# Two-layer graph network on eight cores: a merged start-up program with eight adjacency slots, and every mask of the first attention on GpSimd

## Chip, cores, metric

One Trainium2 chip, all eight cores. Every core runs the same program on its own permutation of the 4096 nodes. The metric is the device time in microseconds (us) of the slowest core.

## What is computed

`x` is 4096 x 128 in float32 and `adj` is a 4096 x 4096 int32 matrix of zeros and ones. Four blocks follow each other, each fed by a layer norm and added back to `x`: a graph attention with scalar logits, a mixture of experts, a two-head graph attention, and a causal self-attention with experts. The change touches the first norm and the first attention only:

```
def _layernorm(x, axis=-1, eps=1e-05): return (x - mean) / sqrt(var + eps)

h = inlayer2 @ W.T + b
f1 = h @ w1 + b1
f2 = h @ w2 + b2
logits = f1[:, None] + f2[None, :]
coefs = softmax(leaky_relu(logits, 0.01) + (-1e9 where adj <= 0), axis=-1)
x = x + coefs @ layernorm(x)
```

## The kernel before

**Names.** `P` = 128, `NT` = 32 tiles of 128 nodes, `CW` = 512 columns in a chunk, `NC` = 8 chunks, `CT` = 4 tiles in a chunk, `QN` = 16 pairs of tiles. A unit `u` is one tile of 128 neighbours against one chunk of 512 queries, so the first attention has 256 units.

**Order of the programs.** A `nc.Block()` is one program on all five engine queues, and all queues meet at its end. Four programs run up to the first counts. `stage_constants` (L99) reads `X` with one DMA, waits for it on SP, and makes the identity matrices on GpSimd. `stage_layernorm` (L120), called from L222, does its statistics (L145) and a chain of small operations on VectorE, one square root on ScalarE (L168), and normalises the 32 tiles on VectorE (L162) into `g.V`; beside that SP issues the small weights (L212 to L217), `in2T` (2 MB, L218) and the first four adjacency reads. The program of `stage_gat_vectors` (L225) multiplies weights (L239, L241), gets `f1` and `f2` with 32 products of `in2T` (L246), converts 14 adjacency pairs to masks in bfloat16 (L566, 0 or -2^60), spreads the extremes of `f2` (L251), works out a grid and the step code of 64 thresholds (L291), converts the last two pairs, and sums `V` (L257) and the code (L262) on TensorE, copied out by L296 and L298. `stage_gat` (L303) then holds everything else of the first attention in one program.

**Adjacency reads and masks.** Pair `n` is one DMA of 512 KB (L559) into one of `GAT_SLOTS` = 4 slots. Slot n % 4 is free once pair n - 4 has been converted by `to_mask` (L566) on VectorE. `g.masks` has room for two chunks.

**The first attention.** For each chunk TensorE counts neighbours at or over each threshold (L480), VectorE picks a stabiliser from the counts (`choose`, L391 to L400), TensorE spreads it into rows (L493) and ScalarE copies one of them (L461). Then comes a ring over the units: VectorE makes the logits (L409), GpSimd adds the mask in place (L370), ScalarE takes the exponential (L469), TensorE multiplies by `g.V` (L512). The ring `gat_logits` has `LS` = 8 slots and `gat_probs` has 6. On VectorE the ring's work alternates with the conversion of the next chunk's masks: two logits, one conversion of a pair. Once a chunk, VectorE also runs `choose`, `alone_out` (L424), `finish` (L429, L433) and four statistics (L96). The order of all this on each queue comes from `chunk_plan`: each piece of work has a due time in units, and the sorted list is walked by every engine.

**Who masks.** `DVE_MASKS` = 16: units 15, 31, 47, ... (16 of the 256) get their mask added by VectorE (L417) and not by GpSimd, due 3 units after their logits:

```
def on_dve(u):
    return u % DVE_MASKS == DVE_MASKS - 1
plan += [(j - LEAD, "logit", c, j), (j - LEAD + 3.0, "mask", c, j), (j, "exp", c, j), (j + LAG, "values", c, j)]
```

Of the kernel before, what the change touches and what calls it, by code (L numbers as in the profile page):

```python
# [41 lines left out]
DVE_MASKS = 16  # L42
# [54 lines left out]


def stage_constants(k, x):  # L99

    nc = k.nc
    x_in, zeroed, made = k.sem("x_in"), k.sem("const_zeroed"), k.sem("const_made")
    with nc.Block() as block:
        @block.sync
        def _(sp):
            sp.dma_start(k.X[:], x.rearrange("(t p) f -> p t f", p=P)).then_inc(x_in, 16)
            sp.wait_ge(x_in, 16)

        @block.gpsimd
        def _(pool):  # L110
            pool.memset(k.ones[:], 1.0).then_inc(made, 1)
            for m in (k.ident, k.identb):
                pool.memset(m[:], 0.0).then_inc(zeroed, 1)
            pool.wait_ge(zeroed, 2)
            for m, fill in ((k.ident, 1.0), (k.identb, 1.0)):
                pool.affine_select(out=m[:], in_=m[:], compare_op=ALU.not_equal, fill=fill, base=0,
                                   pattern=[[-1, P]], channel_multiplier=1).then_inc(made, 1)
# [69 lines left out]
def stage_gat_vectors(k, g, a):  # L187

    nc = k.nc
    with ExitStack() as ctx:  # L190
        in2T = k.sb(ctx, "in2T", [P, N], F32)
# [8 lines left out]
        negbig = k.sb(ctx, "gat_negbig", [P, P], BF16)  # L200
        pA = k.ps(ctx, "gat_pA", [P, 2])
# [5 lines left out]
        loaded, steps, prod, f_done = k.sem("gatv_loaded"), k.sem("gatv_steps"), k.sem("gatv_prod"), k.sem("gatv_f")  # L207
        a_done, ends, spread, summed = k.sem("gatv_a"), k.sem("gatv_ends"), k.sem("gatv_spread"), k.sem("gatv_sum")
        coded, totals, filled, done = k.sem("gatv_coded"), k.sem("gatv_totals"), k.sem("gatv_filled"), k.sem("gatv_done")

        def load(sp):
            sp.dma_start(W[:], a["W"]).then_inc(loaded, 16)  # L212
            for i, v in enumerate((a["w1"], a["w2"], a["b"])):
                sp.dma_start(cols[:, i:i + 1], v.rearrange("(p o) -> p o", o=1)).then_inc(loaded, 16)
            for i, v in enumerate((a["b1"], a["b2"])):
                sp.dma_start(cols[:, 3 + i:4 + i], v.rearrange("(o p) -> o p", o=1).broadcast_to([P, 1])).then_inc(loaded, 16)
            sp.dma_start(edge[:], a["bucket_edges"].rearrange("(o n) -> o n", o=1).broadcast_to([P, BUCKETS])).then_inc(loaded, 16)  # L217
            sp.dma_start(in2T[:], a["inlayer2T"]).then_inc(loaded, 16)  # L218
            for n in range(GAT_SLOTS):
                g.read_adj(sp, a["adjT"], n)  # L220

        stage_layernorm(k, "ln0", g.V[:, :, 0:D], load=load)  # L222
        QN = NT // GAT_PAIR
        EARLY = 14
        with nc.Block() as block:  # L225
            @block.sync
            def _(sp):
                for n in range(GAT_SLOTS, QN):
                    g.read_adj(sp, a["adjT"], n)

            @block.gpsimd
            def _(pool):
                pool.memset(g.V[:, :, D:D + 1], 1.0).then_inc(filled, 1)
                pool.memset(negbig[:], -BIG).then_inc(filled, 1)

            @block.tensor
            def _(pe):
                pe.wait_ge(loaded, 16 * 8)
# [6 lines left out]
                for t in range(NT):  # L245
                    mm = nc.tensor.matmul(pf[:, t], in2T[:, t * P:(t + 1) * P], Ac[:], start=(t == 0), stop=True, skip_group_check=True)  # L246
                mm.then_inc(f_done, 1)

                pe.wait_ge(ends, 2)
# [6 lines left out]
                for t in range(NT):  # L256
                    mm = nc.tensor.matmul(pS[:], k.ones[:], g.V[:, t, :], start=(t == 0), stop=(t == NT - 1))  # L257
                mm.then_inc(summed, 1)

# [3 lines left out]
                mm.then_inc(totals, 1)  # L263

            @block.vector
            def _(dve):
                ch = Chain(dve, steps)
                dve.wait_ge(prod, 1)
                dve.tensor_copy(Ac[:], pA[:]).then_inc(a_done, 1)
                ch.link(dve.tensor_tensor(kap[:], pk[:], cols[:, 3:5], ALU.add))  # L270
                for n in range(EARLY):
# [8 lines left out]
                dve.tensor_scalar(g.f2s[:, 1], f2, 1 - SLOPE, None, ALU.mult).then_inc(done, 1)  # L280
                dve.wait_ge(spread, 1)
# [8 lines left out]
                ch.link(dve.tensor_scalar(place[:], f2, low, inv[:, 1:2], ALU.subtract, ALU.mult))  # L290
                dve.tensor_tensor(g.code[:], place[:].unsqueeze(2).broadcast_to([P, NT, BUCKETS]),  # L291
                                  edge[:].unsqueeze(1).broadcast_to([P, NT, BUCKETS]), ALU.is_ge).then_inc(coded, 1)
                for n in range(EARLY, QN):
                    g.to_mask(dve, n)
                dve.wait_ge(summed, 1)
                dve.tensor_copy(g.sumV[:], pS[:]).then_inc(done, 1)  # L296
                dve.wait_ge(totals, 1)
                dve.tensor_copy(g.none[:], pT[:]).then_inc(done, 1)  # L298


def stage_gat(k, g, adjT):
# [12 lines left out]
    with ExitStack() as ctx:  # L314
# [9 lines left out]
        pc = k.ps(ctx, "gat_pc", [P, CT, BUCKETS])  # L324
# [4 lines left out]
        converted, counted, chosen, spread = g.converted, k.sem("gat_counted"), k.sem("gat_chosen"), k.sem("gat_spread")  # L329
        rows_in, alone_in, steps, rsteps = k.sem("gat_rows_in"), k.sem("gat_alone_in"), k.sem("gat_steps"), k.sem("gat_rsteps")  # L330
        logits, masked_pool, masked_dve = k.sem("gat_logits_done"), k.sem("gat_masked_pool"), k.sem("gat_masked_dve")
        probs, used, out_done, out_moved = k.sem("gat_probs_done"), k.sem("gat_probs_used"), k.sem("gat_out"), k.sem("gat_out_moved")

        def on_dve(u):

            return u % DVE_MASKS == DVE_MASKS - 1

        def dve_masks(u):

            return u // DVE_MASKS  # L340

        def chunk_plan(c):

            plan = []
            for j in range(NT):
                plan += [(j - LEAD, "logit", c, j), (j - LEAD + 3.0, "mask", c, j), (j, "exp", c, j), (j + LAG, "values", c, j)]
            plan += [(NT - 1 + LAG + 0.3, "finish", c, 0)]
            plan += [(NT - 1 + LAG + STATS, "stats", c, 0)]
            for q in range(QN):
                plan += [(q * PJ - 42.5, "convert", c, q), (q * PJ - 42.5 + AHEAD + 0.5, "count", c, q)]  # L350
            plan += [(-9.5, "choose", c, 0), (-3.6, "spread", c, 0), (-3.9, "rows", c, 0), (0.2, "alone", c, 0), (-2.2, "alone_out", c, 0)]
            return [(at_ + c * NT, *rest) for at_, *rest in plan]
# [4 lines left out]
        with nc.Block() as block:  # L357
# [5 lines left out]
            @block.gpsimd  # L363
            def _(pool):
                for u in range(U):
                    c, j = divmod(u, NT)
                    if not on_dve(u):
                        pool.wait_ge(logits, u + 1)
                        pool.wait_ge(converted, c * QN + j // PJ + 1)
                        pool.tensor_tensor(L[:, u % LS], L[:, u % LS], NM[:, c % 2, j], ALU.add).then_inc(masked_pool, 1)  # L370

            @block.vector
            def _(dve):
                def convert(c, q):
# [3 lines left out]
                    if c >= 2:  # L378
                        last = (c - 2) * NT + (q + 1) * PJ
                        dve.wait_ge(masked_pool, last - dve_masks(last))  # L380
# [31 lines left out]
                def mask(c, j):  # L412

                    u = c * NT + j
                    if on_dve(u):
                        dve.wait_ge(logits, u + 1)
                        dve.tensor_tensor(L[:, u % LS], L[:, u % LS], NM[:, c % 2, j], ALU.add).then_inc(masked_dve, 1)  # L417

# [17 lines left out]
                for what, c, i in plan:  # L436
                    if what == "logit":
                        logit(c, i)
                    elif what == "mask":
                        mask(c, i)  # L440
# [13 lines left out]
            def _(act):  # L454
                for what, c, j in plan:
# [6 lines left out]
                    elif what == "exp":  # L462
                        if on_dve(u):
                            act.wait_ge(masked_dve, dve_masks(u) + 1)
                        else:
                            act.wait_ge(masked_pool, u + 1 - dve_masks(u))
# [5 lines left out]
            def _(pe):  # L472
                def count(c, q):

                    pe.wait_ge(converted, c * QN + q + 1)
                    if q == 0 and c >= 1:
                        pe.wait_ge(chosen, 3 * c)
                    for j in range(q * PJ, (q + 1) * PJ):
                        for t in range(CT):
                            mm = nc.tensor.matmul(pc[:, t], NM[:, c % 2, j, t * P:(t + 1) * P], g.code[:, j],  # L480
                                                  start=(j == 0 and t == 0), stop=(j == NT - 1), skip_group_check=True)
                    mm.then_inc(counted, 1)

# [40 lines left out]
                for what, c, i in plan:  # L524
                    if what == "count":
                        count(c, i)
# [10 lines left out]
class Gat:  # L537


    def __init__(self, k, ctx):  # L540
# [9 lines left out]
        self.adj_in = [k.sem(f"gat_adj_in{s}") for s in range(GAT_SLOTS)]  # L550
        self.converted = k.sem("gat_converted")

    def read_adj(self, sp, adjT, n):

        c, q = divmod(n, NT // GAT_PAIR)
        slot = n % GAT_SLOTS
        if n >= GAT_SLOTS:
            sp.wait_ge(self.converted, n + 1 - GAT_SLOTS)
        sp.dma_start(self.adj[:, slot], adjT[c, :, q * GAT_PAIR:(q + 1) * GAT_PAIR]).then_inc(self.adj_in[slot], 16)  # L559

    def to_mask(self, dve, n):

        c, q = divmod(n, NT // GAT_PAIR)
        slot = n % GAT_SLOTS
# [1581 lines left out]
```

## Time and profile before

| | |
|---|---|
| median of 3 runs | 1869.13 us (1868.25 to 1874.34) |
| profiled execution | 1872.08 us, span of its slowest core (core 5) 1869.9 us |
| the other cores' spans | 1853.2 to 1868.8 us |
| first mask of the first attention (core 5) | 80.74 us |
| last product of the first attention (core 5) | 448.8 us |
| busy shares over the span | TensorE 87%, VectorE 78%, ScalarE 60%, GpSimd 56% |

The table is read as follows: a span runs from a core's first to its last instruction; the time adds what lies around it, here 2.2 us. The shares are means over stages with different limits, so the stages that the change touches are read on their own. PE is TensorE's matmul, DVE VectorE, ACT ScalarE, POOL GpSimd, SP the queue that issues most DMAs; a "q" behind an engine is its sequencer.

### The profile page before, as it was taken

To read this page: it belongs to the slowest core of one execution; us is meant where nothing else is said; L and a number is where in the kernel's file an instruction comes from. 1 tells how busy PE (TensorE), PEld (TensorE's weight loads), DVE (VectorE), ACT (ScalarE), POOL (GpSimd) and SP (SyncE) were. 2 spreads that over 40 slices of the span, in tenths; PEclk is the share of its full clock that TensorE was granted. 3 is DMA by queue.
4 is the path that set the end of the run, shared out by engine and by line. 5 is a ranking of instruction groups with operands and counts; after the bars stand their busy time and mean duration, and the time that the engine had idled before them with its cause. 6 is when DMAs were issued, how large, how long until landed. Compare 5 with 4: busy or idle time off the path is not lost. (4 is left out here: it accounts for less than half of the span.)

```text
span 1869.9 us, 36639 instructions; the slowest of 8 cores (1853.2 to 1869.9 us)
## 1 busy us (share of the span) xinstructions
PE 1633.3 (87%) x13628; PEld 1035.2 (55%) x13628; DVE 1467.8 (78%) x2772; ACT 1115.6 (60%) x1903; POOL 1055.5 (56%) x877
## 2 busy tenths in 40 slices
PE   2698888888997999899999999999997789999982
PEld 2688888887544444444444444444554356666661
DVE  4699999996677877788888878888523788888865
ACT  0155444455585577687878778778885444444441
POOL 0298888885442077555555555555562366666660
PEclk9999999998798999899999999999998899999995
DMA  6655666521222013232323232323000400000000
GB/s 192 222 167 177 181 180 175 177 68 23 68 91 64 1 57 114 80 102 79 103 69 111 70 98 74 110 72 103 13 1 28 111 1 1 1 2 1 1 1 10
DMA packets 49960, 149.66 MB, mean 80 GB/s; under 512 B 10197, under 2 KB 14357, under 8 KB 49654
## 3 DMA queue, kind: packets, MB, share of 16 engines
q1 hardware_dynamic: 49206, 145.75, 25.7%
q8 instruction: 107, 1.75, 0.4%
q0 software_dynamic: 576, 1.57, 0.3%
q14 instruction: 71, 0.58, 0.1%
HBM read 141.86 MB, written 0.26 MB: 76 GB/s over the span
## 5 line engine op out<-in xcount | busy, mean ns | idle before, releaser
L1097 POOL TENSOR_TENSOR ga_probs_lo<-ga_probs,ga_probs_hi 128x512 f16<-128x512 f32 x363 | 446.2, 1231 | 370.9 <-ACT ga_probs_hi L1259 364.2
L370 POOL TENSOR_TENSOR gat_logits<-gat_logits,gat_nm 128x512 f32<-128x512 f32 x240 | 315.0, 1346 | 96.7 <-DVE gat_logits L409 96.7
L1255 ACT ACTIVATE ga_probs<-ga_pt 128x512 f32<-128x512 f32 x512 | 300.2, 586 | 112.1 <-PE ga_pt L1351 110.5
L1259 ACT ACTIVATE ga_probs_hi<-ga_probs 128x512 f16<-128x512 f32 x512 | 323.4, 632 | 47.8 <-ACT ga_probs L1255 1.5
L1116 DVE CUSTOM_DVE_ANT_0 ga_junk<-ga_pm,ga_nm 128x1024 bf16<-128x1024 f32 x256 | 311.6, 1217 | 45.8 <-PE ga_pm L1304 41.4
L512 PE MATMUL gat_po<-gat_V,gat_probs 128*128 128x129 f32 x2048 | 283.2, 290 | 33.9 <-ACT gat_probs L469 33.9
L469 ACT ACTIVATE gat_probs<-gat_logits,gat_f2s 128x512 f32<-128x512 f32 x256 | 181.6, 723 | 179.4 <-POOL gat_logits L370 130.8
L1653 POOL TENSOR_TENSOR sa_probs_lo<-sa_probs 128x1024 f16<-128x1024 f32 (+2 forms) x192 | 216.5, 1141 | 125.2 <-ACT sa_probs L1779 124.7
L512 PEld LDWEIGHTS gat_po<-gat_V,gat_probs 128*128 128x128 f32 x2048 | 252.8, 198 | 46.9 <-ACT gat_probs L469 42.3
L1779 ACT ACTIVATE sa_probs<-sa_pt 128x1024 f32<-128x1024 f32 (+15 forms) x256 | 159.8, 625 | 177.7 <-PE sa_pt L1724 176.2
L1351 PEld LDWEIGHTS ga_pt<-identb,ga_nm 128*128 128x128 bf16 x2048 | 160.1, 98 | 125.6 <-issue 5.7
L1351 PE MATMUL ga_pt<-identb,ga_nm 128*128 128x128 bf16 x2048 | 200.5, 220 | 0.0
L1346 PE MATMUL ga_pt<-ga_qA,ga_kA 128*128 128x512 f16 x512 | 198.3, 387 | 1.4 <-DVE ga_Z L1200 0.5
L1361 PE MATMUL ga_poA<-ga_probs_hi,ga_V 128*128 128x512 f16 x512 | 197.7, 386 | 1.6 <-ACT ga_probs_hi L1259 1.4
L1348 PE MATMUL ga_pt<-ga_qB,ga_kB 66*128 66x512 f16 x512 | 197.6, 386 | 0.0
L1176 DVE TENSOR_TENSOR ga_probs_lo<-ga_probs,ga_probs_hi 128x512 f16<-128x512 f32 x149 | 112.5, 756 | 90.2 <-ACT ga_probs_hi L1259 88.1
L409 DVE SCALAR_TENSOR_TENSOR gat_logits<-gat_pr,gat_f2s,gat_rows 128x512 f32<-128x512 f32 x256 | 179.5, 738 | 4.8 <-ACT gat_probs L469 3.8
L566 DVE TENSOR_SCALAR gat_nm<-gat_adj 128x1024 bf16<-128x1024 int32 x128 | 146.5, 1147 | 19.6 <-DMA gat_adj<-in_adjT 19.6
L1374 PE MATMUL ga_poB<-ga_probs_lo,ga_V 128*32 128x512 f16 x1024 | 140.0, 387 | 4.9 <-DVE ga_probs_lo L1176 4.9
L1376 PE MATMUL ga_poB<-ga_probs_lo,ga_V 128*1 128x512 f16 x512 | 137.4, 382 | 0.0
L1377 PE MATMUL ga_poB<-ga_probs_hi,ga_V 128*1 128x512 f16 x512 | 137.4, 382 | 0.0
L1796 DVE TENSOR_REDUCE sa_mx<-sa_pm 128x1 f32<-128x512 f32 x192 | 127.5, 687 | 10.8 <-PE sa_pm L1707 7.6
(347 smaller groups left out, 2927.4 us busy)
## 6 DMA issues: line engine op xcount, KB each, us to landing
gat_adj<-in_adjT SPq DMA_DIRECT2D x128, 512.0 KB, 3.8
ga_adj<-in_adj SPq DMA_DIRECT2D x128, 512.0 KB, 3.6
in2T<-in_inlayer2T SPq DMA_DIRECT2D x1, 2048.0 KB, 10.6
sa_KS<-sa_khi SPq DMA_DIRECT2D x16, 128.0 KB
sa_QS<-sa_qhi POOLq DMA_DIRECT2D x8, 128.0 KB, 3.9
sa_KS<-sa_klo SPq DMA_DIRECT2D x8, 128.0 KB
sa_causA<-in_causal_rows SPq DMA_DIRECT2D x1, 512.0 KB
sa_QS<-sa_qlo POOLq DMA_DIRECT2D x4, 128.0 KB, 4.6
```

The lines of the kernel that those rows point to most:

```text
L370: pool.tensor_tensor(L[:, u % LS], L[:, u % LS], NM[:, c % 2, j], ALU.add).then_inc(masked_pool, 1)
L469: nc.scalar.activation(Pr[:, u % PSL], L[:, u % LS], ACT.Exp, bias=g.f2s[:, 0, j:j + 1]).then_inc(probs, 1)
L512: mm = nc.tensor.matmul(po[:, c % 2, t, 0:D + 1], Pr[:, u % PSL, t * P:(t + 1) * P], g.V[:, j, :], start=(j == 0 and t % 2 == 0), stop=Fal ...
L1097: pool.tensor_tensor(Pl[:, n % HSL], Pr[:, n % PSL], Ph[:, n % HSL], ALU.subtract).then_inc(lows_pool, 1)
L1116: dve.tensor_tensor_reduce(junk[:], pm[:, i % 2], NM[c % 2][:, q // 4, keys], 1.0, -2 * BIG, ALU.add, ALU.max, mx[:, c % 2, h, q // 4, q % ...
L1255: nc.scalar.activation(Pr[:, n % PSL], pt[:, n % 2], ACT.Exp).then_inc(probs, 1)
L1259: nc.scalar.activation(Ph[:, n % HSL], Pr[:, n % PSL], ACT.Copy).then_inc(highs, 1)
L1346: nc.tensor.matmul(pt[:, n % 2], kA[:, h, j * P:(j + 1) * P], qA[:, h, queries], start=True, stop=False, skip_group_check=True)
L1348: nc.tensor.matmul(pt[:, n % 2], kB[0:KB, h, j * P:(j + 1) * P], qB[0:KB, h, queries], start=False, stop=False, skip_group_check=True)
L1351: mm = nc.tensor.matmul(pt[:, n % 2, t * P:(t + 1) * P], NM[c % 2][:, t, j * P:(j + 1) * P], k.identb[:], start=False, stop=(t == CT - 1), ...
L1361: nc.tensor.matmul(poA[:], V[:, j, h, 0:2 * DH], Ph[:, n % HSL], start=(j == 0), stop=(j == NT - 1), skip_group_check=True)
L1653: eng.tensor_tensor(Pl[:, u % PSL, :, o:OWN], Pr[:, u % PSL, :, o:OWN], high(u, o), ALU.subtract).then_inc(done, 1)
```

## The change

`stage_constants`, the call of `stage_layernorm` for the first norm, and `stage_gat_vectors` become one program, `stage_start`. Its SP queue issues the weights, `in2T` in two pieces, `X` in two pieces, and then all 16 adjacency pairs of chunk 0. Three small broadcasts (`b1`, `b2`, the bucket edges) move to GpSimd's queue, ahead of its constants. The 32 tiles are normalised on ScalarE with a scale and a shift instead of on VectorE. Eight slots stage the pairs in this program (four of them kept for `stage_gat`). The counts of chunk 0 move from `stage_gat` into the start, after the sum of the code and interleaved pair by pair with the sum of `V`. The copies of the two sums move from VectorE to ScalarE. In `stage_gat` the `mask` entries on VectorE go, and GpSimd adds all 256 masks.

```
-DVE_MASKS = 16
-def stage_constants(k, x):
...
+def stage_start(k, g, a):
...
+            def _(sp):
+                sp.dma_start(W[:], a["W"]).then_inc(loaded, 16)
+                for i, v in enumerate((a["w1"], a["w2"], a["b"])):
+                    sp.dma_start(cols[:, i:i + 1], v.rearrange("(p o) -> p o", o=1)).then_inc(loaded, 16)
+                for i in range(PIECES):
+                    piece = slice(i * PT * P, (i + 1) * PT * P)
+                    sp.dma_start(in2T[:, piece], a["inlayer2T"][:, piece]).then_inc(in2_in[i], 16)
+                for i in range(PIECES):
+                    sp.dma_start(k.X[:, i * PT:(i + 1) * PT], a["x"][i * PT * P:(i + 1) * PT * P].rearrange("(t p) f -> p t f", p=P)).then_inc(x_in[i], 16)
+                for n in range(QN):
+                    g.read_adj(sp, a["adjT"], n)
...
+                pe.wait_ge(coded, 1)
                 for t in range(NT):
                     mm = nc.tensor.matmul(pT[:], negbig[:], g.code[:, t], start=(t == 0), stop=(t == NT - 1))
                 mm.then_inc(totals, 1)
+                for q in range(QN):
+                    pe.wait_ge(y_done, (q + 1) * GAT_PAIR)
+                    for t in range(q * GAT_PAIR, (q + 1) * GAT_PAIR):
+                        mm = nc.tensor.matmul(pS[:], k.ones[:], g.V[:, t, :], start=(t == 0), stop=(t == NT - 1))
...
+                    g.count(pe, k, 0, q)
...
VectorE in stage_start, in order: copy of Ac, kap, 32 bn_stats (a wait for each piece of X), seven small ones,
masks 0 and 1, the Newton chain and the shift, masks 2 and 3, fcol and its extremes, masks 4 and 5,
the grid chain, masks 6 and 7, the code, masks 8 to 15
...
+            def _(act):
+                act.wait_ge(var_in, 1)
+                nc.scalar.activation(std, var, ACT.Sqrt).then_inc(std_out, 1)
+                act.wait_ge(shift_ok, 1)
+                for t in range(NT):
+                    nc.scalar.activation(g.V[:, t, 0:D], k.X[:, t], ACT.Identity, bias=shift[:, t:t + 1], scale=rstd[:, t:t + 1]).then_inc(y_done, 1)
...
-                    if not on_dve(u):
-                        pool.wait_ge(logits, u + 1)
-                        pool.wait_ge(converted, c * QN + j // PJ + 1)
-                        pool.tensor_tensor(L[:, u % LS], L[:, u % LS], NM[:, c % 2, j], ALU.add).then_inc(masked_pool, 1)
+                    pool.wait_ge(logits, u + 1)
+                    pool.wait_ge(converted, c * QN + j // PJ + 1)
+                    pool.tensor_tensor(L[:, u % LS], L[:, u % LS], NM[:, c % 2, j], ALU.add).then_inc(masked, 1)
...
-                        dve.tensor_tensor(L[:, u % LS], L[:, u % LS], NM[:, c % 2, j], ALU.add).then_inc(masked_dve, 1)
...
+        before = n + 1 - (GAT_SLOTS if n >= NT // GAT_PAIR + GAT_SLOTS else 2 * GAT_SLOTS)
+        if before > 0:
+            sp.wait_ge(self.converted, before)
```

## Rows read from the trace of the kernel before

**Rows 1.** Timeline of GpSimd: its first mask (start and length in us, idle before).

```profile
80.74 2.72 POOL L370 TENSOR_TENSOR gat_logits<-gat_logits,gat_nm 128x512 f32<-128x512 f32 x2 [47.63 <-DVE gat_logits L409]
```

**Rows 2.** Timeline of SP: its first DMA issues in the program of `stage_gat`.

```profile
68.92 1.28 SPq L559 DMA_DIRECT2D gat_adj<-in_adjT  x3
```

**Rows 3.** Timeline of VectorE, 14 to 73 us.

```profile
14.78 6.28 DVE L145 BATCH_NORM_STATS2 ln_bn<-X 128x6 f32<-128x128 f32 x32 [14.78 <-PEq L103]
...
24.27 8.29 DVE L162 TENSOR_SCALAR gat_V<-X,ln_st 128x128 f32<-128x128 f32 x32
...
56.94 0.22 DVE L274 TENSOR_TENSOR gat_fcol<-gat_pf,gat_kap 128x64 f32<-128x64 f32 x1
...
60.59 2.29 DVE L291 TENSOR_TENSOR gat_code<-gat_place,gat_edge 128x2048 bf16<-128x2048 f32 x1
...
72.67 0.69 DVE L566 TENSOR_SCALAR gat_nm<-gat_adj 128x1024 bf16<-128x1024 int32 x1 [4.01 <-DMA gat_adj<-in_adjT]
```

**Rows 4.** Timeline of TensorE, 34 to 73 us.

```profile
34.55 13.82 PE L246 MATMUL gat_pf<-gat_Ac,in2T 128*128 128x2 f32 x64 [0.25 <-DVE gat_Ac L269]
...
58.54 8.92 PE L257 MATMUL gat_pS<-gat_V,ones 128*128 128x129 f32 x64
...
68.98 3.89 PE L480 MATMUL gat_pc<-gat_code,gat_nm 128*128 128x64 bf16 x128 [0.58 <-PEq L225]
```

**Rows 5.** Windows of the ring: busy PE, PEld, DVE, ACT, POOL; PEclk, DMA share, GB/s.

```profile
160.00:200.00 40.00, 34.92 (x369) 32.97 (x368) 39.79 (x61) 18.42 (x27) 33.25 (x26) 1.00 0.60 182
...
400.00:445.00 45.00, 43.81 (x363) 40.71 (x363) 34.17 (x60) 28.00 (x41) 41.99 (x37) 1.00 0.00 1
```

**Rows 6.** Timeline of one conversion and the GpSimd masks around it.

```profile
228.25 1.16 POOL L370 TENSOR_TENSOR gat_logits<-gat_logits,gat_nm 128x512 f32<-128x512 f32 x1
...
228.52 1.44 DVE L566 TENSOR_SCALAR gat_nm<-gat_adj 128x1024 bf16<-128x1024 int32 x1
...
229.37 1.61 POOL L370 TENSOR_TENSOR gat_logits<-gat_logits,gat_nm 128x512 f32<-128x512 f32 x1
```

**Rows 7.** DMA issues: KB each, median us from issue to landing.

```profile
in2T<-in_inlayer2T SPq DMA_DIRECT2D x1, 2048.0 KB, 10.6
...
sa_QS<-sa_qhi POOLq DMA_DIRECT2D x8, 128.0 KB, 3.9
...
X<-in_x SPq DMA_DIRECT2D x1, 0.5 KB, 13.5
```

**Rows 8.** A window of the start, columns as in rows 5.

```profile
28.00:32.00 4.00, 0.00 (x0) 0.00 (x0) 4.00 (x17) 0.00 (x0) 0.00 (x0) 1.00 0.98 340
```

**Rows 9.** Group of ScalarE's 128x128 operations with a per-partition scale.

```profile
L837 ACT ACTIVATE moe_share<-moe_eb,moe_coef 128x128 f32<-128x128 f32 x128 | 40.4, 393 | 0.0
```

**Rows 10.** Line L257 alone: its matmuls and weight loads in 2 us.

```profile
60.00:62.00 2.00, 2.00 (x12) 2.00 (x11) 1.00 0.00 0
62.00:64.00 2.00, 2.00 (x20) 2.00 (x20) 1.00 0.00 0
```

**Rows 11.** Timeline around two of VectorE's own masks; last row GpSimd.

```profile
219.37 1.45 DVE L566 TENSOR_SCALAR gat_nm<-gat_adj 128x1024 bf16<-128x1024 int32 x1
...
222.06 1.20 DVE L566 TENSOR_SCALAR gat_nm<-gat_adj 128x1024 bf16<-128x1024 int32 x1
...
223.78 1.04 DVE L417 TENSOR_TENSOR gat_logits<-gat_logits,gat_nm 128x512 f32<-128x512 f32 x1
...
245.50 1.20 DVE L566 TENSOR_SCALAR gat_nm<-gat_adj 128x1024 bf16<-128x1024 int32 x1
246.62 1.64 DVE L417 TENSOR_TENSOR gat_logits<-gat_logits,gat_nm 128x512 f32<-128x512 f32 x1
...
251.95 1.44 DVE L566 TENSOR_SCALAR gat_nm<-gat_adj 128x1024 bf16<-128x1024 int32 x1
...
225.57 6.52 POOL L370 TENSOR_TENSOR gat_logits<-gat_logits,gat_nm 128x512 f32<-128x512 f32 x5 [1.29 <-DVE gat_logits L409]
```

**Rows 12.** Timeline early in the ring: two masks of GpSimd.

```profile
83.78 4.12 POOL L370 TENSOR_TENSOR gat_logits<-gat_logits,gat_nm 128x512 f32<-128x512 f32 x2 [0.32 <-DVE gat_logits L409]
```

More of the change, by code:

```diff
@@ L206, in stage_gat_vectors @@
         pT = k.ps(ctx, "gat_pT", [P, BUCKETS])
-        loaded, steps, prod, f_done = k.sem("gatv_loaded"), k.sem("gatv_steps"), k.sem("gatv_prod"), k.sem("gatv_f")
-        a_done, ends, spread, summed = k.sem("gatv_a"), k.sem("gatv_ends"), k.sem("gatv_spread"), k.sem("gatv_sum")
[L209 to L224, printed above, removed]
+        x_in = [k.sem(f"x_in{i}") for i in range(PIECES)]
+        in2_in = [k.sem(f"in2_in{i}") for i in range(PIECES)]
+        loaded, late = k.sem("gatv_loaded"), k.sem("gatv_late")
+        zeroed, made, filled = k.sem("const_zeroed"), k.sem("const_made"), k.sem("gatv_filled")
+        steps, prod, f_done, shift_ok = k.sem("gatv_steps"), k.sem("gatv_prod"), k.sem("gatv_f"), k.sem("gatv_shift")
+        a_done, ends, spread, summed = k.sem("gatv_a"), k.sem("gatv_ends"), k.sem("gatv_spread"), k.sem("gatv_sum")
+        coded, totals, done = k.sem("gatv_coded"), k.sem("gatv_totals"), k.sem("gatv_done")
+        stats, lsteps, var_in, std_out, y_done, turned, moved = k.norm_sems
+        k.norms += 1
+        mean, var, std, rstd, tmp, shift = (st[:, i] for i in range(6))
         with nc.Block() as block:
@@ L280, in _ @@
                 dve.tensor_scalar(g.f2s[:, 1], f2, 1 - SLOPE, None, ALU.mult).then_inc(done, 1)
+                for n in range(4, 6):
+                    g.to_mask(dve, n)
                 dve.wait_ge(spread, 1)
@@ L472, in _ @@
             def _(pe):
[L473 to L482, printed above, removed]
                 def spread_rows(c):
@@ L549, in __init__, with stage_first @@
         self.masks = k.sb(ctx, "gat_nm", [P, 2, NT, CW], BF16)
-        self.adj_in = [k.sem(f"gat_adj_in{s}") for s in range(GAT_SLOTS)]
-        self.converted = k.sem("gat_converted")
+        self.pc = k.ps(ctx, "gat_pc", [P, CT, BUCKETS])
+        self.adj_in = [k.sem(f"gat_adj_in{s}") for s in range(2 * GAT_SLOTS)]
+        self.converted, self.counted, self.chosen = k.sem("gat_converted"), k.sem("gat_counted"), k.sem("gat_chosen")
+    def stage_first(self, k, ctx):
+        more = k.sb(ctx, "gat_adj2", [P, GAT_SLOTS, GAT_PAIR, CW], I32)
+        self.staged = [self.adj[:, s] for s in range(GAT_SLOTS)] + [more[:, s] for s in range(GAT_SLOTS)]
@@ new lines, in count @@
+    def count(self, pe, k, c, q):
+        QN = NT // GAT_PAIR
+        pe.wait_ge(self.converted, c * QN + q + 1)
+        if q == 0 and c >= 1:
+            pe.wait_ge(self.chosen, 3 * c)
+        for j in range(q * GAT_PAIR, (q + 1) * GAT_PAIR):
+            for t in range(CT):
+                mm = k.nc.tensor.matmul(self.pc[:, t], self.masks[:, c % 2, j, t * P:(t + 1) * P], self.code[:, j],
+                                        start=(j == 0 and t == 0), stop=(j == NT - 1), skip_group_check=True)
+        mm.then_inc(self.counted, 1)
```

135 lines of the change are left out of this document (75 added, 60 removed).

## The prediction

> **What bounds the kernel now.** I read the timeline from the front up to the first mask, then windows of the first attention, then the timeline of one chunk. GpSimd's first mask starts at 80.74 us [rows 1]: until then the ring has nothing to do, and all that follows is shifted by whatever this stretch saves. Inside it no engine is full; it is a row of waits. VectorE starts only at 14.78 us, because the constants' program ends with the landing of `X`, and SP issues the weights no earlier. VectorE then has 6.3 us of statistics, about 3.2 us of small operations and 8.3 us of normalising before TensorE can begin with the products of `in2T`; these take 13.8 us, the sum of `V` 8.9 us and the counts 3.9 us more, behind each other [rows 3, 4]. At 68.92 us the next program begins; the first pair of chunk 1 is requested only there, and `choose` stands behind its conversion, which is made at 72.67, after 4.0 us of waiting for that DMA [rows 2, 3].
>
> In the ring VectorE is busy 39.79 of 40 us, GpSimd 33.25 and TensorE 34.92 [rows 5]. But VectorE's share is not all work. A conversion that starts at 228.52 takes 1.44 us, a conversion with GpSimd idle 0.69 [rows 3, 6]: it ends 0.55 us after GpSimd's mask has ended at 229.41, and GpSimd's next mask, begun at 229.37, takes 1.61 us instead of 1.16, ending 1.0 us after the conversion [rows 6]. The two operations exclude each other, and both engines look full. In the last chunk there are no conversions; GpSimd is busy 41.99 of 45 us and TensorE 43.81 [rows 5].
>
> **The start, part by part.** The new program has four pieces of work whose order decides.
>
> Landing of `X`. Four small issues and `in2T` now go ahead of it. At some 0.45 us an issue `in2T` is asked for near 2.7 us. Its 2.1 MB take 6.2 us at the 340 GB/s of a full window [rows 8]; `X` took 13.5 us from issue to landing, start included [rows 7]. So 2.7 + 6.2 + 13.5 = 22.4 us at most if nothing behind it takes a share, some 2 us less if the start latency is paid once. I take 21.5. Bounds: 18, and 36 if the eight adjacency reads behind it share evenly (8.4 MB at 340 GB/s is 25 us, and `in2T`, with four such reads behind it, took 10.6 us, so some sharing there is [rows 7]).
>
> VectorE up to the code. Statistics of the second piece 3.1 us (half of 6.28), the two small chains 3.2 us (21.06 to 24.27), eight conversions at a pace of 0.60 us (0.69 less the overlap at the ends) 4.8 us, and `fcol` to the grid 2.6 us (56.94 to 60.59, less a wait of 1.1 that the conversions now cover) [rows 3]: 21.5 + 13.7 = 35.2. With the code's 2.29 us, coded at 37.5. The pairs land at 1.54 us each from 23 us on, so pair 7 is there at 34. The 8.3 us of normalising leave VectorE; on ScalarE 32 operations at 40.4/128 = 0.32 us [rows 9] take 10.1 us from about 28.7, done at 39, beside the rest. The products of `in2T` take 13.8 us from about 9 us and hide completely. GpSimd's three issues cost it about 0.5 us each and land after 3.9 us for 128 KB [rows 7]; VectorE waits for them ahead of the statistics, near 8 us, 8 us before the first piece of `X`: nothing. If that cover were gone they would cost what they exceed it by.
>
> The tail on TensorE. The sum of the code (1.1 us at full pace) must wait for the code. Then sixteen pairs, each with four matmuls of `V` and eight counts. Of `V` 12 instructions fit into one 2 us window and 20 into the next [rows 10]: at about 61.9 us TensorE's pace went from 0.214 to 0.112 us, though both rows print a granted clock of 1.00, as the records begin only then. It is the step between the two levels, 1.2 and 2.4 GHz, some 3.4 us after this line's first instruction at 58.54 [rows 4], which followed a stretch in which TensorE was mostly idle. Counts are 3.89/128 = 0.030 us each [rows 4]. A pair is 4 x 0.112 + 8 x 0.030 = 0.69 us at full pace, 1.3 at half. The code's sum at half pace ends at 39.2, one and a half pairs follow until the step near 41.2, the rest takes 14.5 x 0.69 = 10.0: 51.2, with the change-overs 51.5. Pairs 8 to 15 are requested as conversions 0 to 7 are made and land by 46.2, so DMA is not last here. With the copy on ScalarE and the program's end the next program starts at about 52, against 68.92. After that the path is unchanged: the read of pair 16 is again asked for there, and the first mask follows 11.8 us after (80.74 - 68.92). TensorE's row spreading was at half pace already. **Start: 17 us less**, first mask near 64.
>
> **The masks.** Sixteen additions leave VectorE and go to GpSimd. The regular cycle of two logits, one conversion and two GpSimd masks takes 2.69 us (219.37 to 222.06 [rows 11]). A mask on VectorE, 1.64 us, sits in 245.50 to 251.95, two cycles that last 6.45 us instead of 5.37: 1.08 us. The other one of a chunk (1.04 us) sits in 222.06 to 228.52 together with a copy (0.5 us between the conversion's end and the mask's start), 6.46 us [rows 6, 11]. With the copy alone the same steps come to 5.65: conversion issued at 225.3, blocked until 225.9, the next one issued at 227.7. So 0.81 us. Mean 0.95. The moved mask itself fills a hole: GpSimd waits 1.29 us for a logit there [rows 11]. Twelve masks in the ring's body (31 to 207): -11.4 us. Unit 15 falls where GpSimd has a backlog: 1.11 more for it, less 0.45 of blocking saved, +0.65. Last chunk: unit 223 fills a hole, 239 and 255 cost GpSimd 0.66 each, +1.1. **Ring: -9.7 us.** Ends: the durations of the rows times sixteen, 16 x 1.34 = -21 us, and +8 us (rival 1).
>
> The rest is untouched. Sum against the profiled execution: 1872.1 - 17.2 - 9.7 = 1845.2 us; that execution lies 2.95 us over the median of the runs, so against the median 1842.
>
> **A rule that speaks against.** Conversion and mask exclude each other in the rows for nearly their whole length [rows 6]. The Trainium skill, SBUF — State Buffer, section Who interferes with whom, says of the pair of ports that VectorE shares with GpSimd that it is an exclusive lock, held for a whole instruction. By that rule alone the moved mask only lengthens the lock's total, and the sum would be 1860; the trace agrees on the blocking.
>
> **Rivals.**
> 1. The shared resource is the bound. A mask holds it 1.11 us on GpSimd and about 0.6 on VectorE (1.04 and 1.64 with waiting [rows 11]): 16 x 0.51 = +8 us in the ring, total 1869 - 17 + 8 = 1860. For: both engines look full in regular cycles. Against: GpSimd is idle a sixth of the ring [rows 5]. Chance 0.13.
> 2. `X` shares evenly with the adjacency reads and lands at 33 to 36. Everything on VectorE slides by 12 or more, pairs 8 to 15 are asked for later, the code is ready at 50, TensorE ends at 65: start -3, total 1856. For: 10.6 us for `in2T`. Chance 0.10.
> 3. TensorE's tail stays at half pace: 16 x 1.3 = 20.8 instead of 12 us, start -8, total 1851. For: it is mostly idle before the code for several us. Against: the step came 3.4 us after the line began. Chance 0.12.
> 4. Slower. GpSimd gets stuck in the other alternation: at 83.78 two masks take 4.12 us, because a conversion between them is served first each time [rows 12]; a mask then costs 2.06 us (4.12 / 2) instead of 1.34 (half a cycle). VectorE runs ahead until the eight slots are full, and that ended it after six masks. Without the sixteen masks on VectorE to break its rhythm it could return. Price 0.72 us a mask; beyond 37 masks more than now it eats the 27 us, and half of the 256 would give 1842 + 92 = 1934. Chance 0.04.
> 5. The edits are worth nothing net (the conversion of pair 16 and the spreading slide, and the ring swallows the gain): 1869. Chance 0.03.
>
> **Numbers.** My case has 0.58, its own range 1833 to 1852. About 0.3% (5.6 us) is what a measurement of this kernel can tell from no change. My case and rivals 1 to 3 are faster by more than that: 0.93; rival 5 and a mix of 1 and 2 are the same: 0.04; slower 0.03. The low end takes 20 us from the start and the whole 20 of the ring: 1829; the high end is rival 1: 1860.
>
> **What would show it.** `X` in two landings near 16 and 21.5 us; code at 35 to 38; the last count near 51; pair 16 requested near 52; first mask near 64. Ring from first to last product 10 us shorter, chunk period 45.6 instead of 47.5 us, GpSimd's holes of 1.29 us gone, VectorE still near full. I am wrong if the last pair's landing or the normalising ends the start, if masks of 2 us are common, or if a later stage moves by more than 3 us.

## The result, and the profile after

The changed kernel takes 1847.84 us in the median of 4 runs (1846.44 to 1849.62); the kernel before took 1869.13 us in the median of three (1868.25 to 1874.34). The ratio is 0.9879, with a 95% interval of 0.9855 to 0.9903: 1.2% faster. Executions in which one half of the chip ran at a lower granted clock, such as a fourth of the kernel before with 1897.12 us, are left out of all medians and ratios in this text. The forecast was 1842 us with a range of 1829 to 1860. The profiled execution took 1846.44 us; its slowest core is core 4 with a span of 1844.6 us, and the other spans are 1828.5 to 1841.6 us. In the medians the time fell by 21.3 us, where the forecast had 27.

All landmarks below are means over the eight cores, read on each core's timeline. The cores differ by up to 6 us in one execution, so single cores of two kernels should not be compared. A conversion or the code is placed by its start, the last count by its end.

```
mean of 8 cores, us     code begins  last count ends  pair 16 converted  first mask  ring   after the ring
before                  59.22        71.26            71.62              79.66       368.86 1416.3
after                   35.94        53.84            58.77              67.03       359.63 1410.1
```

The ring is the stretch from the first mask to the end of the last product of the first attention. The start gave 12.6 us and the ring 9.2 us. The mean span also lost 6.2 us behind the first attention, where nothing was changed; more on that below.

The first view is the timeline of VectorE on core 4 of the kernel after (start, us, then engine, line, operation and idle time before):

```profile
17.46 3.19 DVE L280 BATCH_NORM_STATS2 ln_bn<-X 128x6 f32<-128x128 f32 x16 [8.07 <-DMA X<-in_x]
21.00 3.18 DVE L280 BATCH_NORM_STATS2 ln_bn<-X 128x6 f32<-128x128 f32 x16 [0.36 <-DMA X<-in_x]
...
34.59 2.28 DVE L322 TENSOR_TENSOR gat_code<-gat_place,gat_edge 128x2048 bf16<-128x2048 f32 x1
...
47.41 0.69 DVE L597 TENSOR_SCALAR gat_nm<-gat_adj 128x1024 bf16<-128x1024 int32 x1 [0.54 <-DMA gat_adj<-in_adjT]
56.24 0.69 DVE L597 TENSOR_SCALAR gat_nm<-gat_adj 128x1024 bf16<-128x1024 int32 x1 [8.14 <-DMA gat_adj<-in_adjT]
```

`X` lands at 17.5 and 21.0 us (forecast 16 and 21.5), and the code begins at 34.6 (35.2). The last conversion of chunk 0 ends at 48.1; then VectorE waits 8.14 us for pair 16, though the DMA engines move nothing from 48 to 52 us. That read is requested only in the next program, as the timeline of SP on core 4 shows:

```profile
52.40 7.41 SPq L578 DMA_DIRECT2D gat_adj<-in_adjT  x6
```

Requested at 52.4, and its conversion starts at 56.24, 3.8 us later. Over the cores this took 3.6 to 5.9 us. TensorE on core 4:

```profile
37.02 1.87 PE L257 MATMUL gat_pT<-gat_code,gat_negbig 128*128 128x64 bf16 x32 [5.64 <-DVE gat_code L322]
38.70 1.21 PE L262 MATMUL gat_pS<-gat_V,ones 128*128 128x129 f32 x4
...
40.15 1.02 PE L262 MATMUL gat_pS<-gat_V,ones 128*128 128x129 f32 x4
...
41.23 0.69 PE L262 MATMUL gat_pS<-gat_V,ones 128*128 128x129 f32 x4
41.76 0.40 PE L588 MATMUL gat_pc<-gat_code,gat_nm 128*128 128x64 bf16 x8
42.00 0.69 PE L262 MATMUL gat_pS<-gat_V,ones 128*128 128x129 f32 x4
...
51.66 0.40 PE L588 MATMUL gat_pc<-gat_code,gat_nm 128*128 128x64 bf16 x8
```

The step from half to full pace is there: the first block of `V` and its counts take 1.45 us (38.70 to 40.15), the later ones 0.76 (41.23 to 42.00, to be set beside 0.69 in the forecast). The last count ends at 52.05 (forecast 51.5). ScalarE's normalising and GpSimd's first mask on the same core:

```profile
28.43 12.42 ACT L333 ACTIVATE gat_V<-X,ln_st 128x128 f32<-128x128 f32 x32 [2.36 <-DVE ln_st L297]
```

```profile
64.59 2.73 POOL L399 TENSOR_TENSOR gat_logits<-gat_logits,gat_nm 128x512 f32<-128x512 f32 x2 [60.02 <-DVE gat_logits L437]
```

Normalising runs at 0.39 us a tile and ends at 40.85, ahead of the products, which reach its last tiles near 51: hidden. The first mask of this core at 64.6 matches the forecast of 64, but core 4 is an early core; the mean is 67.0. Then the ring, in the windows of core 4 (columns as in [rows 5]), and the conversions beside the masks in its lines from 140 to 340 us (busy us, mean ns of one, idle us before and releaser):

```profile
160.00:200.00 40.00, 36.27 (x373) 33.72 (x372) 39.79 (x62) 20.04 (x29) 37.86 (x28) 1.00 0.58 184
```

```profile
L399 POOL TENSOR_TENSOR gat_logits<-gat_logits,gat_nm 128x512 f32<-128x512 f32 x140 | 191.5, 1403 | 9.8 <-DVE gat_logits L437 9.8
...
L597 DVE TENSOR_SCALAR gat_nm<-gat_adj 128x1024 bf16<-128x1024 int32 x70 | 87.4, 1249 | 0.0
```

VectorE is as full as before (39.79 of 40 us), GpSimd rose from 33.25 to 37.86 us and TensorE from 34.92 to 36.27 [rows 5]. The same 200 us hold 140 masks and 70 conversions, against 136 masks (128 on GpSimd) and 68 conversions before.

### The profile page after: what moved, and what is told of

Its sections match the earlier page's. It is cut to its first block and busy times, and to the rows that moved or that the text cites. A ratio compares the mean times of both kernels' runs of the same rounds, so it can differ in the third digit from the quotient of the medians.

```text
span 1844.6 us, 36640 instructions; the slowest of 8 cores (1828.5 to 1844.6 us)
## 1 busy us (share of the span) xinstructions
PE 1638.0 (89%) x13628; PEld 1033.6 (56%) x13628; DVE 1449.3 (79%) x2723; ACT 1129.1 (61%) x1937; POOL 1081.8 (59%) x896
## 5 line engine op out<-in xcount | busy, mean ns | idle before, releaser
L399 POOL TENSOR_TENSOR gat_logits<-gat_logits,gat_nm 128x512 f32<-128x512 f32 x256 | 342.5, 1374 | 74.0 <-DVE gat_logits L437 74.0
L517 PEld LDWEIGHTS gat_po<-gat_V,gat_probs 128*128 128x128 f32 x2048 | 245.2, 192 | 35.7 <-ACT gat_probs L485 22.6
L597 DVE TENSOR_SCALAR gat_nm<-gat_adj 128x1024 bf16<-128x1024 int32 x128 | 145.1, 1136 | 14.6 <-DMA gat_adj<-in_adjT 14.5
```

The lines of the kernel that those rows point to most:

```text
L517: mm = nc.tensor.matmul(po[:, c % 2, t, 0:D + 1], Pr[:, u % PSL, t * P:(t + 1) * P], g.V[:, j, :], start=(j == 0 and t % 2 == 0), stop=Fal ...
```

## Experiments

Interval and ratio are always against the kernel before, run on the same chip as the variant; in the groups of runs that kernel has medians from 1869.1 to 1876.2 us, so times of two groups can't be compared to the microsecond. Where a variant's spans are compared, they are means of eight cores as above.

### 1 and 2: each half of the change alone

The first variant keeps the new start and puts the 16 masks back on VectorE:

```
+        def on_dve(u):
+            return u % DVE_MASKS == DVE_MASKS - 1
...
-                    pool.wait_ge(logits, u + 1)
+                    if not on_dve(u):
+                        pool.wait_ge(logits, u + 1)
```

> The changed kernel with the sixteen masks put back on VectorE; only the new start is left of the change. If the two parts add up: first mask of GpSimd at 67.0 us in the mean of the cores (79.6 before, 67.0 in the changed kernel), from first mask to last product 368.9 us as before, time 12 to 13 us under the kernel before (ratio 0.9930 to 0.9937). If a shorter start only moves waiting into the ring (ring over 372 us): less than 9 us gained. If the two parts help each other: ring under 366 us.

Measured: 1856.81 us in the median, ratio 0.9882 (0.9839 to 0.9926); first mask 67.16, ring 368.87. The two landmarks are those of the first expectation, but the ratio lies under the 0.9930 to 0.9937 that it worked out from them: the time fell by more than the start explains (see the end of the next section). The second variant is the kernel before with one number changed:

```
-DVE_MASKS = 16
+DVE_MASKS = 1024
```

> The kernel before with all 256 masks on GpSimd and nothing else changed. Theory (the moved masks fill GpSimd's holes of 1.29 us): first mask unchanged at 79.6 us in the mean, ring 368.9 to about 359.6 us, chunk period 47.5 to 46.0, time 9 us less (ratio 0.995). Rival (the shared resource of conversion and mask is the bound, each mask holds it 0.51 us longer on GpSimd): ring 377 us, ratio 1.004. Rival (masks of 2 us become common): ring over 380 us.

Measured: 1864.29 us, ratio 0.9956 (0.9913 to 1.0); first mask 78.68, ring 359.26. The interval of the time reaches 1, so this gain is shown by the ring and not by the time. The halves do not touch each other: the start alone moves the first mask by 12.5 us and the ring by nothing, the masks alone take 9.6 us off the ring. That the moved masks only lengthen a shared total (rival 1, a ring of 377) falls.

### 3 and 4: the wait for pair 16, and the order on TensorE

SP requests the first four pairs of chunk 1 in the start already, where slots are free:

```
-                for n in range(QN):
+                for n in range(QN + GAT_SLOTS):
                     g.read_adj(sp, a["adjT"], n)
...
-                for n in range(QN, NC * QN):
+                for n in range(QN + GAT_SLOTS, NC * QN):
```

> The changed kernel with the reads of pairs 16 to 19 issued by the first program, behind pair 15, instead of after its end. Theory (the path runs over the read of pair 16, 3.5 to 5.9 us from issue to conversion depending on the core, because its conversion stands ahead of choose): that wait goes whole, first mask 3.3 to 5.5 us earlier, 4.3 in the mean (67.0 to 62.7), the cores' first masks closer together, ring unchanged, time 4 us less than the changed kernel. Rival (choose is then held by TensorE's clock in the row spreading or by the counts): under 1.5 us gained.

Measured: 1842.01 us, ratio 0.9805 (0.9764 to 0.9846). The last count is where it was (53.82), but pair 16 is converted at 54.21 instead of 58.77 and the first mask starts at 62.26: 4.8 us earlier. The conversion of pair 16 on core 4 of this variant:

```profile
52.77 0.69 DVE L597 TENSOR_SCALAR gat_nm<-gat_adj 128x1024 bf16<-128x1024 int32 x1 [5.26 <-PEq L203]
```

It waits for the end of the first program, on TensorE's sequencer, and no longer for a DMA. The other edit sums `V` tile by tile ahead of the code, while VectorE still works on the grid:

```
+                for t in range(NT):
+                    pe.wait_ge(y_done, t + 1)
+                    mm = nc.tensor.matmul(pS[:], k.ones[:], g.V[:, t, :], start=(t == 0), stop=(t == NT - 1))
+                mm.then_inc(summed, 1)
                 pe.wait_ge(coded, 1)
...
                 for q in range(QN):
-                    pe.wait_ge(y_done, (q + 1) * GAT_PAIR)
...
                     g.count(pe, k, 0, q)
```

> The changed kernel with the 32 sums of V on TensorE ahead of the sum of the code, not interleaved with the counts. Theory (TensorE's own work after the code ends the start, not the landing of the last pair): sums end at 41 us beside ScalarE's normalising, sum of the code 42, then the counts follow the conversions, which end near 48 to 50: last count near 49 in the mean instead of 53.8, first mask 3 to 5 us earlier. Rival (landing and conversion of pair 15 end the start already): less than 1 us. Rival (the wait for the normalising makes TensorE late for the code): later than now.

Measured: 1844.14 us, ratio 0.9822 (0.977 to 0.9874); last count 49.07, first mask 61.84. TensorE on core 4 of this variant:

```profile
40.97 1.10 PE L261 MATMUL gat_pT<-gat_code,gat_negbig 128*128 128x64 bf16 x32
41.90 3.20 PE L587 MATMUL gat_pc<-gat_code,gat_nm 128*128 128x64 bf16 x104
...
46.53 0.41 PE L587 MATMUL gat_pc<-gat_code,gat_nm 128*128 128x64 bf16 x8 [0.80 <-DVE gat_nm L596]
```

The sum of the code now takes 1.10 us instead of 1.87, close to the forecast's 1.1 at full pace, and the counts catch up with the conversions and wait for them. The conversions in turn wait for their reads: on this core the last seven of chunk 0 stand behind waits of 0.5 to 1.3 us for `gat_adj`. The last count now hangs on the landing of the last adjacency pairs; the bare read of pair 16 behind it is still there (4.3 us of waiting on this core).

### 5 and 6: slots, and who normalises

All pairs use four slots:

```
-        before = n + 1 - (GAT_SLOTS if n >= NT // GAT_PAIR + GAT_SLOTS else 2 * GAT_SLOTS)
+        before = n + 1 - GAT_SLOTS
```

> The changed kernel with pairs 4 to 15 of chunk 0 waiting for one of four slots, as before, and not for one of eight. Theory (in the changed start TensorE's 16 pairs after the code are last, about 5 us behind the conversion of pair 15): pair 4 is asked for only after conversion 0 at 26 us and two more at a time behind it, the conversion of pair 15 moves from 48.6 to about 51 us in the mean, its count still comes at 53.8: first mask within 1 us of 67.0. Rival (the eight slots carry the new start): conversion 15 at 54 or later and first mask over 69 us.

Measured: 1852.62 us in two runs, ratio 0.9898 (0.9853 to 0.9944); first mask 69.44, last conversion of chunk 0 at 52.35, 3.7 us later. My theory missed: eight slots are worth 2.4 us. The rival's first mask came (over 69), though its conversion of pair 15 at 54 or later did not. VectorE's timeline on core 2 of this variant shows how:

```profile
39.01 0.69 DVE L594 TENSOR_SCALAR gat_nm<-gat_adj 128x1024 bf16<-128x1024 int32 x1 [1.66 <-DMA gat_adj<-in_adjT]
39.62 2.28 DVE L322 TENSOR_TENSOR gat_code<-gat_place,gat_edge 128x2048 bf16<-128x2048 f32 x1
```

Conversions 4 to 7 stand ahead of the code on VectorE and wait for their reads (the row shows the last of them), so the code itself begins 2.7 us later in the mean (38.60 against 35.94). I had looked only at the end of the conversions, where TensorE covers the delay, and not at what stands behind the waiting ones.

The other variant normalises on VectorE, as the kernel before did, and takes the 32 operations off ScalarE:

```
+                for t in range(NT):
+                    dve.tensor_scalar(g.V[:, t, 0:D], k.X[:, t], mean[:, t:t + 1], rstd[:, t:t + 1], ALU.subtract, ALU.mult).then_inc(y_done, 1)
                 for n in range(2, 4):
                     g.to_mask(dve, n)
```

> The changed kernel with the 32 tiles normalised on VectorE behind the Newton chain, as before, and not on ScalarE. Theory (VectorE's chain to the code is on the path): 8.3 us more ahead of the code, code from 35.9 to about 44 us, its sum and the 16 pairs behind it, first mask from 67.0 to 75 us, most of what the new start gained. Rival (the code is held by landings, so part of the 8.3 us is hidden): code at 41 or earlier, first mask under 72 us.

Measured: 1857.77 us, ratio 0.9927 (0.9905 to 0.995); code at 43.35, first mask 74.15. The theory holds, with 0.9 us of the 8.3 hidden. Of the 12.6 us of the start, 7.1 come from ScalarE's taking this work.

### 7: both edits of the start

> The reads of pairs 16 to 19 in the first program and the sums of V ahead of the code's sum, together. If the two waits stand behind each other (theory): last count 49.1, conversion 16 right behind it at 49.5 to 50, first mask 67.0 - 4.8 - 5.2 = 57.0 us in the mean, time about 1837 to 1838 against 1847.8. If with the counts done early the read of pair 16, issued behind pair 15 whose conversion ends at 48.6, is last: first mask 58 to 59. Ring unchanged at 359 us in both cases.

Measured: 1841.23 us in the median, ratio 0.9834 (0.981 to 0.9857); first mask 58.41, pair 16 converted at 50.25. The second branch of the expectation held: on core 4 the conversion of pair 15 and then that of pair 16 each wait for their own read. The edits give 8.6 us together, less than the sum of 4.8 and 5.2.

### 8 and 9: the exclusion, taken away

In the ring, half or all of the conversions of chunks 1 to 7 go to ScalarE. The mask is the same, -2^60 or 0:

```
+    def on_act(self, n):
+        return n >= NT // GAT_PAIR and n % 2 == 1
...
+        k.nc.scalar.activation(self.masks[:, c % 2, q * GAT_PAIR:(q + 1) * GAT_PAIR], self.staged[slot], ACT.Identity, bias=self.nb[:],
+                               scale=BIG).then_inc(self.converted_act, 1)
```

(In the second of them the condition `n % 2 == 1` is left out.)

> The changed kernel; of chunks 1 to 7 every second pair of masks is made on ScalarE (identity with scale and bias, the same values), so VectorE holds what it shares with GpSimd half as often. Theory (the ring runs at GpSimd's masks plus the conversions that exclude them: 2 x 1.115 + 0.45 = 2.69 us a cycle): a cycle without VectorE's conversion is bound by ScalarE (two exponentials of 0.72 and about 1.05 us for 1024 elements, 2.5 us) or GpSimd (2.23 us), mean cycle 2.45 to 2.6, ring 359.6 to 335 to 350 us, GpSimd's masks at 1.15 us more often. Rival (the ring is bound by TensorE or by the waits around choose and finish): ring within 4 us of 359.6. Rival (the exponentials are delayed by the conversions in front of them): ring over 364 us.

> The changed kernel with every conversion of chunks 1 to 7 on ScalarE, so that VectorE holds what it shares with GpSimd only in small operations. Theory (exclusion is what made the conversions cost GpSimd 0.45 us): GpSimd's masks all near 1.15 us, busy sum of the 256 masks from 342.5 to about 297 us; the bound is now ScalarE, 2 x 0.66 + 1.07 = 2.4 us a cycle with exponentials back to back, or TensorE, about 40.5 us a chunk: ring 320 to 330 us, no better than the 325.5 of half the conversions by more than 5. Rival (the exclusion was not the cause, and half the conversions only took load off VectorE): GpSimd's masks stay at 1.27 us in the mean.

Measured: with half of them, 1813.91 and 1815.54 us, without an interval; ring 325.50. With all, 1793.51 us in the median of two, ratio 0.9566 (0.9502 to 0.9631); ring 309.36. Both rings are shorter than expected (335 to 350 and 320 to 330): GpSimd's masks came out as in the theories. With half the conversions an inner chunk takes 41.0 us, 2.56 a cycle, inside the expected 2.45 to 2.6, and only the ring was added up too long from it. With all of them it takes 38.7 us, 2.42 a cycle, near the 2.4 put on ScalarE; there the 40.5 us a chunk put on TensorE were too high. The lines of the ring from 140 to 340 us, with half on ScalarE (core 7):

```profile
L400 POOL TENSOR_TENSOR gat_logits<-gat_logits,gat_nm 128x512 f32<-128x512 f32 x157 | 194.2, 1274 | 6.9 <-DVE gat_logits L438 6.9
```

and with all (core 3), then its window:

```profile
L400 POOL TENSOR_TENSOR gat_logits<-gat_logits,gat_nm 128x512 f32<-128x512 f32 x166 | 186.1, 1161 | 15.7 <-DVE gat_logits L438 15.7
...
L615 ACT ACTIVATE gat_nm<-gat_adj,gat_nb 128x1024 bf16<-128x1024 int32 x78 | 88.4, 1133 | 0.0
```

```profile
180.00:340.00 160.00, 157.70 (x1715) 153.36 (x1713) 109.73 (x210) 148.96 (x199) 148.73 (x134) 1.00 0.64 192
```

A mask's mean goes from 1403 over 1274 to 1161 ns, though the masks themselves are untouched. Only the conversions beside them are fewer and then gone. The Trainium skill, SBUF — State Buffer, section Who interferes with whom, says that ScalarE never waits for others at these ports, and that VectorE and GpSimd share a pair exclusively; the trace agrees, with 1133 ns for each conversion on ScalarE and masks at 1161. Over the whole ring 256 masks at 0.21 us less (1374 ns in the kernel after, 1161 here) are 55 us, and the ring became 50 us shorter.

That the exclusion is gone is shown by the masks. That its end alone gave the 50 us is not: the same edit also takes the conversions' own work, 0.69 us each, off VectorE, and no run does one without the other. An estimate says that the exclusion alone could have been enough for a ring 14% shorter: in the 200 us of the kernel after, 140 masks at 1.16 us are 162 us of GpSimd, and VectorE without 70 waits of 0.56 us (1249 less 690 ns) has 161 us of work, so both would stand a fifth lower with every conversion left where it was. TensorE is now busy 157.70 of 160 us in its window: the bound has changed.

### 10 to 12: the parts put together, and the masks once more

> Everything that gained: the changed kernel with the reads of pairs 16 to 19 in the first program, the sums of V ahead of the code's sum, and every second conversion of chunks 1 to 7 on ScalarE. If the gains add (theory): first mask 58.4, ring 325.5, last product at 384 us in the mean, time 8.6 + 34.1 us under the changed kernel, 1847.8 to about 1805. If the earlier start meets the ring's first chunk with its reads late: ring 330 or more.

Measured: 1806.52 us, ratio 0.9634 (0.9587 to 0.9681); first mask 58.98, ring 325.54. The gains add.

> All conversions of chunks 1 to 7 on ScalarE, with the eight early adjacency reads and the sums ahead of the counts in the start. If the parts add: first mask near 58.5 us (mean of the cores), the ring near 309 us, time 65.7 - 58.5 = 7 us under the 1794.2 of the kernel with the conversions alone, 1787. Rival: the ring, now bound by TensorE, swallows part of the earlier start, because chunk 1's masks are not ready sooner: first mask 58.5, ring 313 or more, time 1791 or more.

Measured: 1787.68 us, ratio 0.9528 (0.9511 to 0.9545); first mask 59.29, ring 309.08. The first theory holds, with the first mask 0.8 us later than forecast: the earlier start (6.4 us) comes through and the ring swallows none of it. This is the fastest version of the study, 4.7% under the kernel before.

The last variant is this kernel with the edit of experiment 1, so that 16 masks stand on VectorE again, each waiting for ScalarE's conversion too.

> The same kernel with 16 of the 256 masks back on VectorE. My theory: with the conversions gone from VectorE the placing of the masks no longer matters, since TensorE is full in the ring: ring within 3 us of its twin's 309. Rival: a mask on VectorE costs its time wherever it stands (GpSimd waits for the next logit): ring 5 to 10 us longer than the twin's, as the change under study gained 9.

Measured: 1790.55 us in two runs, ratio 0.9545 (0.9524 to 0.9565); ring 311.93, which is 2.8 us over its twin, just inside the theory's 3. Its window on core 1:

```profile
180.00:340.00 160.00, 159.58 (x1678) 152.86 (x1678) 115.30 (x222) 145.92 (x196) 139.81 (x123) 1.00 0.60 185
```

GpSimd has 9 us less work than in the window of experiment 9, and TensorE is full all the same. What was worth 9.2 us in the kernel under study is worth 2.8 here: most of what the move of the masks paid hung on VectorE's being full with conversions and waits.

## Why the prediction came out as it did

**Landing of `X`.** Right: 17.5 and 21.0 us against 16 and 21.5. The eight reads behind `in2T` and `X` did not take an even share (rival 2 falls).

**VectorE up to the code.** Right in size: 34.6 on core 4, 35.9 in the mean, 35.2 forecast. Normalising was mis-sized, 12.4 us instead of 10.1 (0.39 us an operation in a row of 32, not the 0.32 of [rows 9]), and hidden, as said.

**TensorE's tail.** The step to full pace came (rival 3 falls), on core 4 between 40 and 41 us. The term that was off is the pair: 0.76 us instead of 0.69. I took 0.112 us for a product of `V` from a block of them standing alone [rows 10]; between counts four take 0.53 us (41.23 to 41.76), not 0.45. In the mean the last count ended at 53.8, not 51.5: 0.7 us are the later code, 1.0 the pairs (14.5 by 0.07), and 0.6 remain.

**From there to the first mask.** Here the start's sum failed: its term "17 us less" (17.2 in the final sum) measured 12.6. It carried over 11.8 us from the start of the program to the first mask, taken from one core. The mean of that stretch over the cores was 12.4 us before and is 12.8 after, and core 5 alone had 11.8 before and has 14.2 after. Most of what differs between the cores is the read of pair 16: from its request to its conversion it takes 3.6 to 3.8 us on five cores and 5.1 to 5.5 on three before, and 3.6 to 3.8 on four and 5.1 to 5.9 on four after. I had seen that this read becomes bare: before, the counts ran beside it (its conversion came 0.4 us after them in the mean), and after, it is requested only when they are done (4.9 us). I priced it at core 5's 3.75 us (68.92 to 72.67); experiment 3 shows 4.8. The base was off too: core 5, on which I worked, started its ring 1.1 us later than the mean before. Against the forecast the terms are +0.7 (code), +1.6 (rest of the tail), +0.9 (pair 16 and what follows it: 13.2 us from the last count, where the forecast had 0.5 + 11.8) and +1.1 (base): 4.3 of the 4.4 us missing.

**The masks.** Right in the sum: 9.2 us against 9.7, and 9.6 when they are moved alone. The parts are less good, and they made up for each other. Measured from first exponential to first exponential, an inner chunk took 47.6 us in the mean before and takes 46.0 now (on core 4 it alternates between 45.5 and 46.4): 1.6 us less, where the two places in [rows 6, 11] had promised 1.9 and a period of 45.6. The first chunk, where the sum had 0.3 us, gave 2.2, and the last but one, where it had 0.95, gave 0.1. The stretch from the last chunk's first exponential on became 1.2 us longer, as forecast (1.1). That the total came so near is in part luck. Rival 1, the sum by the shared ports alone, would have needed a ring of 377; the reason given against it decided, namely that GpSimd had idle time to give. But the exclusion named there was the right thing to look at: it does not forbid this change, and experiments 8 and 9 start from it.

**Rival 4**, the other alternation, is present in small: 18 masks of about 2 us on every core instead of 8. Six stand at the head of the ring as before, and two at the head of each of the six chunks from the second on. At 0.72 us, ten more cost at most 7 us by that rival's price, and they are inside the measured 9.2. The point from which it decides, 37, was far off.

**What lies behind the ring** is 6.2 us shorter in the mean (1416.3 to 1410.1), though the forecast held that nothing there moves by 3 us. About half of it is in the two-head attention (913.7 to 910.5 us from VectorE's first operation to its last). The two kernels with the old start have 1416.3 and 1415.4 here, and the twelve with the new one lie between 1408.2 and 1413.6, each in one execution. The spans of the other executions say that a part is real. In the mean of cores and executions, experiments 1, 3 and 4, all with the new start, have spans 15.9, 31.2 and 29.9 us under the kernel before on the same chip, 2.4 to 4.0 us more than their first mask and ring account for; experiment 2, with the old start, has 8.4 us, some 2 less than its own account. So 2 to 4 us seem to belong to the new start, in a way that no run shows, and the forecast had nothing for them. They did not bring the measured time nearer to the forecast: the medians of the slowest core fell by 21.3 us, near the 21.8 of start and ring.

## What to carry to other kernels

When work moves to an engine that seems full, ask what its share consists of: here VectorE and GpSimd each counted waiting for the other as work, and GpSimd had idle time besides. So 16 moved masks paid, and giving the conversions to a third engine paid five times as much in the ring (50 against 9 us). When a program boundary is moved, list what was issued behind the old one and ran beside other work; a read that stays behind the new boundary is bare (4.8 us here). Price a landmark by the mean of all cores, as one core can be 1 to 3 us off it. And behind an operation that waits for data, look at what is queued: that was the miss of the four slots.

## What the runs showed of the hardware

The same lag, two winners. Two stretches of the timeline on core 4 of the kernel after:

```profile
73.62 1.96 POOL L399 TENSOR_TENSOR gat_logits<-gat_logits,gat_nm 128x512 f32<-128x512 f32 x1
...
73.89 0.67 DVE L597 TENSOR_SCALAR gat_nm<-gat_adj 128x1024 bf16<-128x1024 int32 x1
```

```profile
83.17 1.16 POOL L399 TENSOR_TENSOR gat_logits<-gat_logits,gat_nm 128x512 f32<-128x512 f32 x1
...
83.44 1.44 DVE L597 TENSOR_SCALAR gat_nm<-gat_adj 128x1024 bf16<-128x1024 int32 x1
```

Each conversion starts 0.27 us after a mask of GpSimd has started. The first runs unhindered in 0.67 us and its mask takes 1.96; the second is held and its mask takes 1.16. The Trainium skill, SBUF — State Buffer, section Who interferes with whom, says that whoever issues first gets the pair for the whole instruction. By the starts in these rows that would be GpSimd both times. Here the measurement decides: the recorded start does not tell who holds the ports. The first order lasts for six masks at the head of the ring and then gives way to the other; what flips it was not tried.

An int32 to bf16 conversion of 128x1024 takes ScalarE 1.13 us, against 0.67 to 0.69 on VectorE alone and 1.44 on VectorE when it is held by a mask. In this ring the slower engine is the better place for it.

One read of 512 KB into an idle set of DMA engines took from 3.6 to 5.9 us from its request to its conversion, by core; cores 0, 3, 5 and 7 were the slow ones in the profile of after, and 0, 2 and 6 in that of before. Why those is not known.
